# Ranking part of the columns ahead of a counting sort and part during it, and loading the sorted pairs by two queues

**Trace summary.** One profiled execution on the slowest core, in us unless ns is written; L12 is line 12 of the kernel. 1 busy time (PEld: TensorE's weight loads), 2 busy tenths in 40 slices (PEclk: granted clock), 3 DMA queues, 4 the chain that ended last, 5 costly groups with the idle time before them and its releaser, 6 DMA issues.

```text
span 4133.4 us, 104869 instructions
## 1 busy us (share of the span) xinstructions
PE 2772.6 (67%) x25649; PEld 2120.1 (51%) x25657; DVE 2706.2 (65%) x4587; ACT 1821.7 (44%) x4421; POOL 2799.2 (68%) x2446
## 2 busy tenths in 40 slices
PE   0788888888617777776777767777444441676554
PEld 0566666666515555554555545555333331665443
DVE  9433333333229999997888868888678883887554
ACT  2334333433207777765666656666222220444000
POOL 0577777777608888878999979999799994000000
PEclk9999999999855555555555555555555555555555
DMA  4233333333357777765555445555799992333564
GB/s 125 92 131 131 132 132 131 131 132 132 112 27 210 213 211 209 206 190 149 160 160 161 143 142 161 159 161 151 230 320 321 322 320 54 91 87 88 174 195 138
DMA packets 749901, 675.01 MB, mean 163 GB/s; under 512 B 285662, under 2 KB 645851, under 8 KB 749820
## 3 DMA queue, kind: packets, MB, share of 16 engines
q1 hardware_dynamic: 711500, 550.56, 46.6%
q0 software_dynamic: 38320, 123.48, 8.3%
HBM read 459.87 MB, written 213.70 MB: 163 GB/s over the span
## 4 chain that ended last, share of the span: by engine, by line
POOL 46%; issue 31%; DVE 10%; PE 8%; SPq 1%; POOLq 1%; DMA 1%; ACT 1%; DVEq 1%; ACTq 0%
POOL work L558 29%; POOL rec_d L579 16%; PE acc L1376 4%; DVE work L1084 2%; SPq L446 1%; DVE key L830 1%; PE TX L1347 1%; DVE H L980 1%; DVE early L1070 1%; DVE work L1007 1%; POOL Rr L603 1%; PE W L1334 1%; DVE dplace L831 1%; POOLq L590 1%; PE H L1347 1%
## 5 line engine op out<-in xcount | busy, mean ns | idle before, releaser
L558 POOL TENSOR_TENSOR work<-work,xg 128x512 f32<-128x512 f32 x1632 | 2018.1, 1352 | 289.5 <-ACT work L657 262.2
L980 DVE TENSOR_REDUCE H<-work 128x64 f32<-128x1024 f32 x816 | 999.8, 1225 | 269.7 <-POOL work L558 256.3
L579 POOL DMA_INDIRECT rec_d<-work,pos_i x782 | 750.4, 960 | 371.4 <-issue 237.7
L1376 PE MATMUL acc<-work,ohd 128*128 128x147 bf16 x4080 | 693.8, 325 | 138.0 <-DVE work L1022 121.3
L1320 PE MATMUL TX<-T,early 128*128 x9792 | 490.8, 177 | 429.4 <-ACT xg L698 225.0
L1320 PEld LDWEIGHTS TX<-T,early 128*128 128x128 bf16 x9792 | 407.4, 108 | 597.8 <-ACT xg L698 280.9
L657 ACT ACTIVATE work<-W 128x512 f32<-128x512 f32 x1224 | 666.7, 603 | 37.5 <-PE W L1369 24.2
L1369 PE MATMUL W<-wstack,early 99*128 99x256 bf16 x2448 | 617.2, 407 | 3.1 <-ACT work L657 2.9
L1376 PEld LDWEIGHTS acc<-work,ohd 128*128 128x128 bf16 x4080 | 469.5, 140 | 256.6 <-issue 186.2
L676 ACT ACTIVATE work<-acc 128x384 bf16<-128x384 f32 x408 | 213.9, 524 | 497.3 <-DVE acc L995 497.3
L1255 PE MATMUL acc<-w2s,early 128*128 128x256 f32 x1568 | 379.8, 385 | 10.6 <-DVE work L867 4.1
(11 more groups left out here) (231 smaller groups left out, 3147.8 us busy)
## 6 DMA issues: line engine op xcount, KB each, us to landing
early<-gathers_d SPq DMA_DIRECT2D x408, 256.0 KB, 2.7
ohd<-ohd_d SPq DMA_DIRECT2D x816, 128.0 KB, 2.5
work<-rec_d SPq DMA_DIRECT2D x204, 512.0 KB, 4.7
gathers_d<-early SPq DMA_DIRECT2D x204, 256.0 KB, 3.8
early<-gathers_d SPq DMA_DIRECT2D x408, 128.0 KB, 2.8
rowbuf<-place_d SPq DMA_DIRECT2D x204, 128.0 KB, 3.8
ohd_d<-ohd SPq DMA_DIRECT2D x204, 128.0 KB, 3.6
rowbuf<-dplace_d SPq DMA_DIRECT2D x204, 128.0 KB, 3.1
```

The source lines that it names most:

```text
L558: return eng.tensor_tensor(w, w, xi, ALU.mult)
L579: pool.indirect_dma_start(rec_d, bass.IndirectOffsetOnAxis(pos_i[0:m, k:k + 1], 0), rec32[0:m, r, k % CK, :], None).then_inc(s_sc[r], 16)
L980: V.tensor_reduce(msg[:, u, :, :], wr[:, u, :, :].rearrange("p q (o i) -> p q o i", o=F), AX, ALU.add)\
L1376: return T.matmul(out, one_hots, x, start=False, stop=False, skip_group_check=True)
```

**Timings so far.**

- time, median of 3 runs: 4139.37 us (4135.83 to 4140.59)
- profiled execution: 4135.46 us, span 4133.4 us
- busy, share of the span: PE 67%, PEld 51%, DVE 65%, ACT 44%, POOL 68%
- 400 to 600 us (in the sort), busy us of 200: PE 175.26, DVE 65.12, ACT 78.91, POOL 151.73; granted TensorE clock 1.00
- 1150 to 1200 us (loads of `tabs`): no engine busy over 0.3 us of 50; DMA engines busy 0.78, 11 GB/s; granted clock 0.50
- 1260 to 1350 us (first pass): PE 70.31, DVE 86.73, ACT 65.11, POOL 76.43 of 90; granted clock 0.52

**Task.**

```python
def _nnconv(x, src, dst, edge_attr, Wn, bn, Wr, b, n_nodes):
    w = jax.nn.relu(edge_attr @ Wn + bn).reshape(E, f_in, f_out)
    msg = jnp.einsum('ei,eio->eo', x[src], w)
    sums = jax.ops.segment_sum(msg, dst, num_segments=n_nodes)
    cnt = jax.ops.segment_sum(jnp.ones((E,), dtype=x.dtype), dst, num_segments=n_nodes)
    aggr = sums / jnp.maximum(cnt, 1.0)[:, None]
    return aggr + x @ Wr + b
...
edge_index = jnp.stack([src, dst])
x = _layernorm(x + _L0_gnn_ref(x, edge_index, edge_attr_16, ...), axis=-1)
x = _layernorm(x + _L1_gnn_ref(x, edge_index, edge_attr_16, ...), axis=-1)
x = _layernorm(x + _L2_gnn_ref(x, edge_index), axis=-1)
x = _layernorm(x + _L3_gnn_ref(x, src, dst), axis=-1)
```

**Patch.** The first 144 of the 784 columns are ranked ahead of the sort as before, with the running count of each block kept in `base`. The other 640 are ranked one block at a time at the start of VectorE's batches 4 to 28, with `same` for these columns made anew in `rowbuf`; the last of them also does the index arithmetic. So that this stands in straight code, VectorE's first 36 batches are unrolled instead of 4. GpSimd waits for the second part of `pos_i` ahead of column 144. The loads of `tabs` are issued in turn by SyncE (the even ones) and ScalarE (the odd ones).

```diff
--- before.py
+++ after.py
@@ -51,6 +51,8 @@
 SG = NC * 2
 RECW = REC + 2 * HID
 PLACES = 35
+SOON = 144
+HEAD = 36
 FILLED = FULL
 FILLS = 16 * (IT - -(-FILLED // (UN * GT)) + 1 + NB)
 RANKED = 832
@@ -177,6 +179,7 @@
 
         er32 = sb("er", [P, UN, GT, REC // 2], fp32)
         er = er32[:].rearrange("p u q c -> p (u q c)").bitcast(bf16).rearrange("p (u q c) -> p u q c", u=UN, q=GT)
+        same_late = rowbuf[0:LANES, 0:PER - SOON]
         prow = rowbuf[:].rearrange("p (r e) -> p r e", r=UN)
         rrow = rowbuf[:].bitcast(i16).rearrange("p (r e) -> p r e", r=UN)
         gathers = early[:, 0:RING * 2 * GE].rearrange("p (s k e) -> p s k e", s=RING, k=2)
@@ -370,11 +373,11 @@
                 return None
             return Batch(at.turn + back, q)
 
-        def batches(eng, step, lag):
-
-            for g in range(4):
-                step(Batch(0, g))
-            with eng.Fori(0, SG // 8 - 1) as turn:
+        def batches(eng, step, lag, head=4):
+
+            for g in range(head):
+                step(Batch(g // 8, g % 8))
+            with eng.Fori(head // 8, SG // 8 - 1) as turn:
                 for h in range(8):
                     step(Batch(turn + (4 + h) // 8, (4 + h) % 8))
             for g in range(SG - 8, SG + lag):
@@ -442,7 +445,8 @@
             sp.wait_ge(s_blank, FILLS)
             for r in range(SLOTS):
                 sp.wait_ge(s_sc[r], 16 * scattered_in(r))
-            with sp.Fori(0, IT) as i:
+            with sp.Fori(0, (IT + 1) // 2) as half:
+                i = 2 * half
                 sp.dma_start(tabs[:, bass.ds(i * (UN * GT), UN * GT), :],
                              turn_recs[bass.ds(i, 1), :, :, KO // 2 + 2:REC // 2].rearrange("a p t c -> (a p) t c"))\
                   .then_inc(s_tab, 16)
@@ -571,6 +575,8 @@
             pool.wait_ge(s_blank, FILLS)
             for k in range(FULL + 1):
                 c, r = k // CK, k // CK % SLOTS
+                if k == SOON:
+                    pool.wait_ge(s_rows, 2)
                 if k % CK == 0:
                     pool.wait_ge(s_rec, c + 1)
                 if k % HALF == 0:
@@ -647,6 +653,15 @@
             act.wait_ge(s_ones, 1)
             form_chunk(Batch(0, 0))
             batches(act, hidden_batch, 1)
+            act.wait_ge(s_blank, FILLS)
+            for r in range(SLOTS):
+                act.wait_ge(s_sc[r], 16 * scattered_in(r))
+            pairs_of = rec_d.rearrange("(i p t) c -> i p t c", p=P, t=UN * GT)
+            with act.Fori(0, IT // 2) as half:
+                i = 2 * half + 1
+                act.dma_start(tabs[:, bass.ds(i * (UN * GT), UN * GT), :],
+                              pairs_of[bass.ds(i, 1), :, :, KO // 2 + 2:REC // 2].rearrange("a p t c -> (a p) t c"))\
+                   .then_inc(s_tab, 16)
 
             def matrices(ph, t, u, b):
 
@@ -824,23 +839,29 @@
                 V.tensor_tensor(rec[:, r, :, 5 * F:6 * F], ea_r[:, r, :, :], rec[:, r, :, 3 * F:4 * F], ALU.subtract)\
                     .then_inc(s_rec, 1)
 
+            def places_from(a, b):
+
+                turn_edges = UN * GT * P
+                at, t, t2 = (v[:, a:b] for v in (pos_i, tmp_i, tmp2_i))
+                link(V.tensor_scalar(at, pos[:, a:b], -1.0, None, ALU.add))
+                link(V.tensor_scalar(t, at, P - 1, (UN * GT).bit_length() - 1, ALU.bitwise_and, ALU.logical_shift_left))
+                link(V.tensor_scalar(t2, at, shift, UN * GT - 1, ALU.logical_shift_right, ALU.bitwise_and))
+                link(V.tensor_tensor(t, t, t2, ALU.bitwise_or))
+                link(V.tensor_scalar(t2, at, (1 << 24) - turn_edges, None, ALU.bitwise_and))
+                V.tensor_tensor(at, t, t2, ALU.bitwise_or).then_inc(s_rows, 1)
+
             dve.wait_ge(s_same, NB)
             early_rec = -(-CK * RECW // PER)
+            soon = count[:, 0:SOON]
             for a in range(NB):
-                link(V.tensor_tensor_scan(count[:], same[:, a, :], same[:, a, :], base[:, a:a + 1], ALU.add, ALU.max))
-                link(V.copy_predicated(pos[:], same[:, a, :].bitcast(i16), count[:]))
+                link(V.tensor_tensor_scan(soon, same[:, a, 0:SOON], same[:, a, 0:SOON], base[:, a:a + 1], ALU.add, ALU.max))
+                V.tensor_copy(base[:, a:a + 1], count[:, SOON - 1:SOON])
+                link(V.copy_predicated(pos[:, 0:SOON], same[:, a, 0:SOON].bitcast(i16), soon))
                 if a == early_rec:
                     V.memset(rec[:, 0, :, KO:KO + 4], 1.0).then_inc(s_ones, 1)
                 if a == early_rec + 1:
                     records(Batch(0, 0))
-            turn_edges = UN * GT * P
-            link(V.tensor_scalar(pos_i[:], pos[:], -1.0, None, ALU.add))
-            link(V.tensor_scalar(tmp_i[:], pos_i[:], P - 1, (UN * GT).bit_length() - 1, ALU.bitwise_and,
-                                 ALU.logical_shift_left))
-            link(V.tensor_scalar(tmp2_i[:], pos_i[:], shift, UN * GT - 1, ALU.logical_shift_right, ALU.bitwise_and))
-            link(V.tensor_tensor(tmp_i[:], tmp_i[:], tmp2_i[:], ALU.bitwise_or))
-            link(V.tensor_scalar(tmp2_i[:], pos_i[:], (1 << 24) - turn_edges, None, ALU.bitwise_and))
-            V.tensor_tensor(pos_i[:], tmp_i[:], tmp2_i[:], ALU.bitwise_or).then_inc(s_rows, 1)
+            places_from(0, SOON)
             V.memset(rec[:, 1:, :, KO:KO + 4], 1.0).then_inc(s_ones, 1)
 
             def parts(v):
@@ -855,7 +876,18 @@
             dve.wait_ge(s_x, 48)
             parts(X)
 
+            def late_places(a):
+
+                late = count[:, SOON:]
+                link(V.tensor_scalar(same_late, blk[:, SOON:], float(a), None, ALU.is_equal))
+                link(V.tensor_tensor_scan(late, same_late, same_late, base[:, a:a + 1], ALU.add, ALU.max))
+                link(V.copy_predicated(pos[:, SOON:], same_late.bitcast(i16), late))
+                if a == NB - 1:
+                    places_from(SOON, PER)
+
             def matrices_out(at):
+                if isinstance(at.turn, int) and 4 <= at.g < 4 + NB:
+                    late_places(at.g - 4)
                 if at.half == 0 and batch(at, -2):
                     records(batch(at, -2))
                 if batch(at, 2):
@@ -867,7 +899,7 @@
                         V.tensor_tensor(to[:, k:k + 2, :], ring_out[2 * (b.q % 2) + j].rearrange("p (k w) -> p k w", k=2),
                                         b2r[:].unsqueeze(1).to_broadcast([P, 2, HID]), ALU.add).then_inc(s_wrec, 1)
 
-            batches(dve, matrices_out, 2)
+            batches(dve, matrices_out, 2, HEAD)
             dve.wait_ge(s_tab, 16 * IT)
             link(V.tensor_copy(src2_i[:], tab[:, 1, :]))
             link(V.tensor_scalar(sources[:, PAD:PAD + NT], src2_i[0:1, :], shift + 1, None, ALU.logical_shift_right))
```

**Outcome.** The kernel now needs 1.2% less time.

The changed kernel took 4087.98 us (median of 4 runs, 4083.03 to 4093.77) beside 4139.98 us for the kernel before in the same comparison: a ratio of 0.9876, 95% interval 0.9864 to 0.9889. The profiled execution's span went from 4133.4 to 4084.4 us.

What follows compares the result with a forecast made beforehand. GpSimd was taken to pace the sort at 1.265 us per scatter, and SyncE's issue to limit the loads after it. The terms 52 - 3 + 19 = 68 us take 4139 to 4071 us, range 4048 to 4095.

Steps and rivals of the forecast that it cites:

- The earlier start: Ahead of the sort: ranking 144 columns lets the first scatter start at 82.5 instead of 134.75 us, 52 us gained.
- the second gate: Ahead of the sort: fills of unused records, issued from 56.3 to 80.3 us and unmoved, put the first scatter at 82.5.
- The sort's own length: In the sort: deferred ranking brings VectorE to 4.65 of 5.06 us per batch; some batches exceed GpSimd's pace, 3 us charged.
- The loads by two queues: After the sort: issue limits the 51 loads; two queues take 71 us down to about 52, 19 us gained.
- The way to slower: Early sort: added VectorE work starves TensorE, clock falls 1.0 to 0.5, 7 us per batch, about 4450 us; slower 0.03.
- Everything behind: Stages behind the sort and the loads: all serial and unchanged, with no term in the sum.

**Why the prediction was right, and where its terms were off.**

The kernel became faster by 52.0 us in the median (4139.98 to 4087.98), inside the forecast range of 4048 to 4095 us but 17 us above the forecast of 4071. The main cause is that ranking only 144 of the 784 columns lets GpSimd's 782 scatters start 52.9 us earlier, at 81.86 instead of 134.75 us, in a stage that GpSimd paces from end to end. With the ranking alone changed the kernel took 0.9912 of the time before (0.9895 to 0.9928), about 36 us less. So the direction and the main mechanism were forecast rightly. That the time fell inside the range owes something to the range's width: two terms came out worse than forecast, by 12.2 and 7.5 us, and the first for a reason that the forecast did not have.

- *The earlier start was put at 52 us.* It was 52.9. The scan of 144 columns takes 0.52 us, the predicated copy 0.31 and the keeping of the count 0.15, one block 0.97 us (from 41.77 to 42.74) instead of 2.95. The fills of unused records were named as the second gate, at 82.5 us; the last of them lands at 80.84 and the first scatter starts at 81.86. That gate was named rightly, but it costs only about 1 us over the records'. An inference that no run tested: ranking fewer columns still would bring next to nothing until the fills and the records' first batch are both earlier.
- *The sort's own length was to grow by 3 us.* It grew by 15.2, and this is the term that failed most. The forecast asked whether VectorE, at about 4.65 us of work in a batch of 5.06, would be late with records. It wasn't: GpSimd waited 0.9 us for it in all. What the forecast left out is that the added operations lengthen GpSimd's own instruction. The 782 scatters took 765.5 us instead of 750.4, and 13.3 of the 15.1 us lie in 15 scatters of 1.80 to 1.93 us instead of 0.96. With 25 scans of 640 columns added to the kernel before, whose ranking was left as it was, the scatters took 765.5 us as well, with 25 predicated copies 755.3, and with 50 one-input operations 753.1. A lengthened scatter ended 0.76 to 0.78 us after the end of the scan that it had started in, 0.79 to 0.81 after a copy's and 0.82 to 0.84 after a one-input operation's, as if all but the first 0.1 to 0.2 us of its work came only then. In the changed kernel it is the scan, the longest of the three operations at 1.55 us, that the scatters start inside of; the copy runs while a held scatter finishes. A multiplication and an addition in place of the copy gave 778.7 us, and there the addition too held a scatter in each of the 25 blocks, to 0.82 to 0.84 us after its end. VectorE's additions to the records, whose one tensor input lies in PSUM, don't do this. In the kernel before, 100 scatters start inside such an addition with over 0.25 us of it left, and each took 0.96 or 0.97 us. The Trainium skill, GPSIMD Engine Reference, section Key points, says that GpSimd shares its SBUF interfaces with VectorE, with contention from instructions with two SBUF inputs or in a two-port performance mode. These runs agree for operations with two SBUF inputs and for indirect DMAs, with the scans' 15.1 us beside them. The one-input operations held scatters too, so the number of inputs alone doesn't decide; whether they fall under the page's second case isn't shown. Nor does any run show which access of the scatter is held.
- *The loads by two queues were to save 19 us.* They saved 11.5 in the trace (from 74.9 to 63.4 us between the first issue and VectorE's start), and 10.2 with this part alone (ratio 0.9974, 0.9965 to 0.9984). The forecast rightly refused to halve them, but it gave no working for its 52 us: the DMA engines' share of 0.78 that it quotes, taken as it stands, would leave 0.78 of 71, 55.5 us, and save 16. It took the queue's issue for the limit because landing showed no backlog (3.5 us). From two queues one load comes every 1.18 us instead of 1.42, each issue takes 1.85 us instead of 0.84, and a load lands after 6.4 us. So one queue alone was already within 17% of what two reach, and something behind both seems to be the limit. The Trainium skill, DMA: Bandwidth & Descriptors, section Issuing engines are not separate DMA queues, says that the queues end on the same 16 DMA engines and that a second issuer saves only issue time. The trace agrees that little is to be had: 11.5 of 74.9 us were gained. Whether the engines' handling of 8-byte pieces or the forming of descriptors is the limit wasn't tried.
- *The way to slower was a TensorE starved into its lower clock.* In 120 to 130 and 140 to 150 us the granted clock was indeed 0.83 in the mean, so part of each stretch ran at the lower level. TensorE had stood still for 2.88 us until 119.75 and for 2.81 us until 142.83, each time waiting for ScalarE; eight matmuls that take 1.89 us at 1.00 took 3.27 and 3.68 us behind that. Each time the clock was back at 1.00 in the next 10 us. Over 222 to 1080 us it was 0.99. GpSimd waited 0.9 us for records in the whole sort, so the dips cost next to nothing.
- *Everything behind was to be unchanged.* From VectorE's first table operation to the end both kernels take 2934 us.

The sum with the measured terms, 52.9 - 15.2 + 11.5 = 49.2 us, is the difference of the spans (49.0).

**What to carry to other kernels.**

Moving work from ahead of a stage into it gives back the full time that it kept the stage's pacing engine waiting, less what it then slows that engine: here 52.9 us less 15.2. The idle time of the engine that takes the work is only half the question; the other half is what its operations do to the pacing engine's own instructions, and VectorE operations whose tensor inputs all lie in SBUF beside GpSimd's indirect DMAs are such a case. The longer the operation, the more it can cost (25 scans of 1.55 us: 15.1 us; 25 copies of 0.88 us, 12 of which caught a scatter: 4.9). A DMA queue whose loads land without a backlog may still be close to a limit behind it: here a second queue shortened the interval of the loads by only 17%, and the sign was that each load's landing grew from 3.5 to 6.4 us.

**What the runs showed of the hardware.**

- A GpSimd indirect DMA takes 0.96 us undisturbed. One that starts inside a VectorE operation over 640 columns whose tensor inputs lie in SBUF, with over 0.2 us of it left, ends a fixed time after that operation: 0.76 to 0.78 us after a scan (1.55 us long), 0.79 to 0.81 after a predicated copy (0.88), 0.82 to 0.84 after an addition with two inputs (0.83) and after a one-input operation (0.49). An addition with one tensor input in PSUM and one in SBUF (512 columns, 0.69 us) doesn't hold it: 100 cases, 0.96 or 0.97 us each.
- A scatter is not held when the operation begins after it: at 159.78 us one takes 0.96 us though the comparison starts 0.25 us into it. A long operation can hold only the one scatter that starts inside it, so 25 scans cost 15.1 us and not 25 times 1.55.
- 16 KB loads in 8-byte pieces: every 1.42 us from one queue, every 1.18 us from two, with 3.5 and 6.4 us from issue to landing, at 11 and 14 GB/s. The DMA busy share in the profile's rows reads 0.80 and 1.67; a value above 1 can't be a share of time, presumably because packets that overlap are counted each, so it isn't a measure of how full the engines are.
